# Expert stage of a fused layer: 135 tiles of 256 tokens in place of 71 tiles of 512

**Trace summary.** The page is one execution under the profiler, slowest core; times in us unless marked ns, Lnnn a source line. Parts: engine busy times, 40 slices in busy tenths (PEclk is TensorE's granted clock), DMA queues, the critical chain, the costliest instruction groups (busy, mean ns, idle before and its releaser), DMA issues. The chain is left out here.

```text
span 5263.0 us, 97727 instructions
## 1 busy us (share of the span) xinstructions
PE 4287.1 (81%) x33714; PEld 3502.9 (67%) x33714; DVE 2861.7 (54%) x5709; ACT 2160.4 (41%) x3576; POOL 1319.9 (25%) x1234
## 2 busy tenths in 40 slices
PE   6899899897468888888877759999999999998323
PEld 4666676665346666566577658888888888887222
DVE  1699999999623333233366664545455555544222
ACT  1344444443311111111122236666665666665222
POOL 1144454445501111111155530000000000001655
PEclk8999999998756776677755559999999999999555
DMA  2444545443177777778444444434343434342777
GB/s 91 127 154 153 158 158 162 149 155 106 61 165 188 188 184 186 180 183 195 129 142 143 139 139 138 136 134 141 129 145 125 149 125 149 125 143 95 253 239 249
DMA packets 529756, 803.94 MB, mean 153 GB/s; under 512 B 51802, under 2 KB 381372, under 8 KB 524340
## 3 DMA queue, kind: packets, MB, share of 16 engines
q1 hardware_dynamic: 421764, 497.21, 32.2%
q0 software_dynamic: 54000, 171.49, 9.7%
q10 hardware_dynamic: 53696, 131.29, 8.6%
HBM read 502.35 MB, written 297.47 MB: 152 GB/s over the span
## 5 line engine op out<-in xcount | busy, mean ns | idle before, releaser
L1525 DVE TENSOR_TENSOR h_split<-HM,h_split 128x512 fp32r<-128x512 f32 x568 | 386.9, 692 | 554.5 <-ACT h_split L1489 554.5
L1427 PE MATMUL psY<-w_split,h_split 128*128 128x256 f32 x2272 | 640.9, 282 | 0.0
L1428 PE MATMUL psY<-w_split,h_split 128*128 128x256 f32 x2272 | 635.0, 279 | 0.0
L1429 PE MATMUL psY<-w_split,h_split 128*128 128x256 f32 x2272 | 635.0, 279 | 0.0
L1507 ACT ACTIVATE HM<-psH,b_sb 128x512 f32<-128x512 f32 x568 | 389.1, 685 | 564.6 <-PE psH L1429 555.6
L429 DVE SCALAR_TENSOR_TENSOR psF<-XL,dw_sb,psF 128x512 f32<-128x512 f32 x768 | 548.6, 751 | 12.8 <-PE psF L391 12.1
L1427 PE MATMUL psH<-x_split,w_split 128*128 128x512 f32 x1136 | 455.7, 401 | 57.8 <-ACT HM L1507 49.3
L760 PE MATMUL psA<-KT,SEL 96*128 96x96 bf16 (+2 forms) x3072 | 484.4, 325 | 10.6 <-DMA KT<-taps_t 10.4
L652 DVE COPY A<-psA 120x384 f32<-120x384 f32 (+2 forms) x384 | 197.2, 514 | 519.5 <-PE psA L760 519.1
L1414 POOL DMA_DIRECT2D ye<-Y x71 | 54.1, 762 | 1657.5 <-DVE Y L1552 1610.1
L1429 PE MATMUL psH<-x_split,w_split 128*128 128x512 f32 x1136 | 447.1, 394 | 0.0
(11 more groups left out here) (173 smaller groups left out, 8338.9 us busy)
## 6 DMA issues: line engine op xcount, KB each, us to landing
w_sb<-in_w SPq DMA_DIRECT2D x142, 1024.0 KB, 8.1
V<-v_pad SPq DMA_DIRECT2D x880, 96.0 KB
taps_t<-KB SPq DMA_DIRECT2D x64, 768.0 KB, 3.7
KT<-taps_t ACTq DMA_DIRECT2D x144, 288.0 KB, 7.4
xe<-zero ACTq DMA_DIRECT2D x40, 1024.0 KB
p_XR<-xe SPq DMA_DIRECT2D x71, 512.0 KB, 4.7
ye<-Y POOLq DMA_DIRECT2D x71, 512.0 KB, 4.7
X<-in_x SPq DMA_DIRECT2D x64, 512.0 KB, 4.9
```

Source lines behind the costliest of these rows:

```text
L1427: nc.tensor.matmul(out, a[0], b[0], start=start, stop=False)
L1428: nc.tensor.matmul(out, a[0], b[1], start=False, stop=False)
L1429: return nc.tensor.matmul(out, a[1], b[0], start=False, stop=stop)
L1525: return nc.vector.tensor_tensor(part, whole, high, ALU.subtract)
```

**Timings so far.**

| What | Before |
|---|---|
| median of the timed runs | 5248.24 us |
| the profiled execution's own time | 5264.63 us |
| its span in the profile | 5263.0 us |
| TensorE (PE) busy over the span | 4287.1 us (81%) |
| VectorE (DVE) busy | 2861.7 us (54%) |
| ScalarE (ACT) busy | 2160.4 us (41%) |
| GpSimd (POOL) busy | 1319.9 us (25%) |
| DMA moved | 803.94 MB |
| mean granted clock of TensorE | 0.817 of full speed |

**Computes.**

```python
# x: (8, 256, 64, 64) f32 -> t: 32768 tokens of D = 256; F = 1024, E = 8 experts
logits = x @ gate_w + gate_b
idx = jnp.argmax(softmax(logits), axis=-1)          # one expert for each token
prb = jnp.take_along_axis(probs, idx[:, None], axis=1)[:, 0]
C = math.ceil(1.25 * T / E)                         # 5120 rows for each expert
buf = jnp.zeros((E, C, D)).at[idx, pos_safe].set(x, mode='drop')
hmid = jax.nn.relu(jnp.einsum('ecd,edf->ecf', buf, w1) + b1[:, None, :])
ybuf = jnp.einsum('ecf,efd->ecd', hmid, w2) + b2[:, None, :]
y_tok = ybuf[idx, pos_g] * (prb * kept)[:, None]
t = t + y
```

**Patch.**

`TM` goes from 512 to 256, so NJ goes from 71 to 135, and a tile has NT = 2 blocks of 128 tokens instead of 4. The W1 and W2 of a tile are fetched and split as before, once a tile. Each hidden matmul covers 256 columns instead of 512; each output matmul still covers 256 columns, and a tile has 48 of them instead of 96. The buffer `psH` keeps its size, so that its two halves stay in banks of their own. The routing tables built on NJ grow with it.

```diff
-TM = 512
+TM = 256
@@ experts
-        psH = ps("psH", [P, 2, TM])
+        psH = ps("psH", [P, 2, 512])
@@ TensorE, hidden
-                        prod = product(psH[:, m % 2], [W1S[:, s, k, h, P * m:P * (m + 1)] for k in range(2)],
+                        prod = product(psH[:, m % 2, :TM], [W1S[:, s, k, h, P * m:P * (m + 1)] for k in range(2)],
                                        [XS[:, k, h] for k in range(2)], h == 0, h == KC - 1)
@@ ScalarE, tile
-                    nc.scalar.activation(HM[:, m % HB], psH[:, m % 2], ACT.Relu, bias=B1[:, s, m:m + 1]) \
+                    nc.scalar.activation(HM[:, m % HB], psH[:, m % 2, :TM], ACT.Relu, bias=B1[:, s, m:m + 1]) \
```

**Forecast.** TensorE bounds the stage before; after, a loop through the weight splits and Y sums to 15.9 us a tile. 135 tiles take 2150 us, 380 more than 1770, less a little overlap: 5610 us, 7% slower, range 5500 to 5860 us.

**Outcome.** The edit cost 10.3% of the run time.

The kernel with 135 tiles of 256 tokens takes 5786.35 us (median of 4 runs, 5780.99 to 5795.88), against 5247.96 us before in the same comparison: a ratio of 1.1026, 95% interval [1.1007, 1.1045]. It is 538 us, 10.3%, slower. The profiled execution has a span of 5779.4 us.

What follows compares the result with a forecast made beforehand.

Steps and rivals of the forecast that it cites:

- the absolute sum: ScalarE's step in the tile's loop after GpSimd's store and sum: put at 0.85 us.
- The tile before: Expert stage before the change: 24.9 us for each of 71 tiles, about 1770 us, bounded by TensorE.
- The tile after: Expert stage after the change: a loop of 15.9 us a tile, 135 of them 2150 us, 380 us more than before.
- overlap on ScalarE: Neighbouring instructions on ScalarE overlap in the new tile's loop: a little taken off the 380 us, without its own figure.
- the fall of the granted clock: TensorE idles some 3 us between a tile's third and fourth chunk; its clock may fall, adding up to some 100 us and more.
- The way through GpSimd: GpSimd's store and sum in the tile's loop, after Y leaves PSUM: 1.0 us, taken from the wait for it before.
- Y was out: Taking Y out of PSUM, after the low part of W2 in the tile's loop: 0.8 us.
- the stretch from the second relu to the split of the next tokens: ScalarE's part of the loop: first relu behind the absolute sum 0.45 us, six more pairs 4.5, last copies 0.75.
- six pairs of relu and copy: On ScalarE in the tile's loop: about 0.75 us each (half of 685 ns and its like, plus the fixed part), 4.5 us.
- semaphores: Last term of the tile's loop: 0.5 us.
- Weight traffic: Loads of the weights in the expert stage: twice the traffic should still be fetched a tile ahead, so given nothing.

**Why the prediction was right, and where its sizes were off.**

The main cause is a loop of waits that doesn't halve when the tile does. In it VectorE splits W1 and W2, then takes Y out of PSUM, GpSimd stores Y and adds the last sum, ScalarE takes the absolute sum, and only then come the second to eighth relus, the split of the next tokens and the next weights. It takes 15.5 us a tile of 256 tokens at full clock, where TensorE has 12.2 us of work (the tile of a kernel with half of the weights left unsplit and the absolute sum late, in which TensorE never idled); with 512 tokens TensorE had 22.8 us, and the loop hid behind it but for a stall of 0.85 us. The number that shows it: with nothing but the absolute sum moved from behind the first relu to behind the seventh, the 256-token kernel took 5288 us and not 5786, 498 of the 538 us lost, while the same move at 512 tokens gained only 90 us (5168 us). A quarter of the loss, 136 us, is TensorE's clock, which fell behind the gap that the loop leaves on TensorE in most tiles; it went with the gap.

- **Direction and mechanism held.** The prediction said that TensorE's part of a tile halves, that the weights' part doesn't, and that 135 turns of this loop outlast TensorE. Taking half of the split away, all else kept, gave 5430 us. Taking Y before the split of W2 gave 5557 us with the same work, as GpSimd's store and sum then passed beside that split: the place of the work in the loop counts, not its amount alone.
- **The kernel was forecast at 5610 us and took 5786.** The forecast loss was 362 us, the measured one 538. Two terms were mis-sized. The tile before was put at 24.9 us and took 24.07, so the stage was 1709 us and not 1770: 61 us. The tile after was put at 15.9 us and took 16.62: 0.72 x 135 = 97 us. These 0.72 us are 1.10 us of lowered clock, which the sum left out, less 0.38 us by which the loop at full clock was shorter than forecast. The last 18 us are what the forecast took off for overlap on ScalarE. That the tile came out so near is in part luck: errors of opposite sign cancelled inside the loop's sum, as the points below tell.
- **The clock was named but not counted in the sum.** The prediction put the fall of the granted clock behind TensorE's gap at "some 100 us and more", outside the sum. It was 1.1 us a tile, 136 us in all: with 24 matmuls that nobody reads filled into the gap the clock went from 0.91 to 1.00, a tile from 16.62 to 15.52 us and the kernel from 5786 to 5650 us. By the Trainium skill, "TensorE: Matmul & The Clock Gate", "What's actually happening", TensorE has two clocks, 1.2 GHz when it has idled and 2.4 GHz when it has been busy; the trace agrees, with 0.52 of full clock behind a gap of 2.9 us and matmul starts 0.21 us apart instead of 0.114. But gaps of this length didn't bring it down each time: in 113 of 133 tiles it fell (16.82 us a tile), in 20 it didn't (15.43 us).
- **The way through GpSimd was longer than its term.** The prediction counted GpSimd's store and sum as 1.0 us, from ScalarE's wait for them before; it is 1.6: 0.67 us from Y's end to the start of the store, 0.72 for the store, 0.20 for the sum. It was as long before the change (Y out at 4004.66 us, the sum done at 4006.30), but the wait began only when ScalarE had ended its relu at 4005.53, and so showed the end of that way and not all of it. Other terms paid it back. In a tile of the kernel with the filler, all at full clock, the absolute sum took 0.63 us and not 0.85; Y was out 0.6 us behind the split of W2 and not 0.8; the stretch from the second relu to the split of the next tokens took 5.6 us and not 5.7 (six pairs of relu and copy in it 4.6, forecast 4.5); and of the 0.5 us put down for semaphores, which no row had shown, the starts left 0.1. So the loop at full clock came to 15.5 against 15.9.
- **Small instructions have a fixed part.** The copy of 512 columns takes 621 ns and that of 256 takes 407, the relu 685 and 470: the forecast of 0.75 us a pair allowed for this. The Trainium skill, "VectorE: DVE Perf Modes", "The TRN2 errata — SBUF-src ops pay a fixed extra latency per instruction", has a fixed term and a term by element for a ScalarE instruction from SBUF to SBUF; an estimate from its figures is (224 + 256) / 1.2 = 400 ns for the copy, and the trace has 407. At full clock the relus came 0.77 us apart on average, and TensorE started two chunks in about 1.55 us, the same pace; which of the two sets it isn't shown.
- **Weight traffic cost nothing, as forecast.** Loads rose from 142 to 270 of 1 MB; ScalarE waited 4.4 us for them in the whole run.

**What to carry to other kernels.**

Before a tile is halved, add up the work that each tile repeats and find the loop of waits that it stands in; compare that loop, not the busy shares, with the bounding engine's time for the new tile. A reduction or check at the head of an in-order engine's list costs little while the tile is long (90 us here) and stops everything behind it when the tile is short (498 us), so put it where its input has long been ready. Count the clock too: here a gap of 2.9 us on TensorE in each tile cost 1.1 us more on average than the gap itself.

**What the runs showed of the hardware that was not expected.**

- GpSimd's addition of two 128x1 columns took 202 ns in the kernel after, and 829 ns on average when VectorE's subtraction of 128x2048 elements with two inputs in SBUF was under way as it began. It wasn't slowed in proportion: in 132 of 136 tiles it ended 0.05 us behind the end of the subtraction (4009.89 and 4009.84 us in one tile), as if it had been held until then. The Trainium skill, "GPSIMD Engine Reference", "Specifications", says that GpSimd shares its SBUF interfaces with VectorE and meets contention from instructions with two SBUF inputs, which agrees. So VectorE's work that is moved behind the instruction GpSimd waits for can still hold up GpSimd, and stay in the loop through it.
- TensorE's granted clock fell behind gaps shorter than 2.9 us as well: with Y taken out before the split of W2, TensorE idled for some 1.8 us in each tile, and in 48 of 133 tiles its matmuls were 0.21 us apart soon behind the gap (15.76 us a tile, against 14.39 in the rest). With gaps of 1.3 to 1.5 us (half of the weights left unsplit) the granted clock from 3400 to 4800 us was 1.00.
- The same matmul of 256 columns started 0.113 us apart in some tiles and 0.118 us in others of one kernel, all at a granted clock of 1.00: in the kernel before most tiles had 0.118, with the absolute sum late at 512 tokens all had 0.113. No run here tells why.
- Extra matmuls that nobody reads made the kernel 136 us faster, 2.4%.
